# A two-layer state-space and attention kernel: prologue reordered, exponential's table loaded early, second projection put before the first decays

### What is the reference?

```python
mod = (silu(L0_c) @ L0_wmod).reshape(4, 6, 1, 256)       # shift, scale, gate, twice
h = layernorm(x) * (1 + ca) + sa
gate, x_in, B_in, C_in, dt_raw = h @ Wz, h @ Wx, h @ WB, h @ WC, h @ Wdt
xBC = silu(causal_conv4(concat(x_in, B_in, C_in)) + conv_b)
dt = softplus(dt_raw + dt_bias);  dA = exp(dt * -exp(A_log))
# per head, over 256 positions:
state = dA_t * state + dt_t * x_t * B_t;   y_t = state @ C_t
g = (y + D * x) * silu(gate)
x = x + ga * (rmsnorm(g) * norm_w) @ Wout
...                                                       # mixture of experts; layer 1
```

### Which lines change?

The prologue, four parts:

- The modulation rows of layer 0 are made in two stages: shift and scale (`mod_shift`) are stored and loaded back first, the rest and the gate rows later. Layer 1's products have banks of their own, and its rows are finished in the second block.
- The chain that makes `dt` and the cumulative sums moves from the first block to the second, with the first two projections in front of the sums on TensorE, and the first convolution between them on VectorE. The stores and loads of the decays move there too.
- The split of the first group's weights on ScalarE goes in front of the norm's copies; each projection waits for its own part of the weights.
- The negative sign of a pattern is put into a small tile on VectorE, so that GpSimd copies the pattern instead of multiplying it.

The step, two parts: the projection `project(i+1, 1)` goes in front of `decays(i, 0)` (with `out_proj(i-1, 0)` and `project(i+1, 3)` moved up as well), and ScalarE does an exponential of one column at the end of a step, which loads the exponential's table there.

```diff
@@ first block, sync @@
-                sp.wait_ge(mod_chain, MC)
-                sp.dma_start(rows[0], mrow[:, 0]).then_inc(st_mod, 16)
+                sp.wait_ge(mod_chain, 2)
+                sp.dma_start(rows[0, :, 0:2 * D], mrow[:, 0, 0:2 * D]).then_inc(st_mod, 16)
                 sp.wait_ge(st_mod, 16)
                 load_shift_scale(sp, 0)
+                sp.wait_ge(mod_chain, MC)
+                sp.dma_start(rows[0, :, 2 * D:6 * D], mrow[:, 0, 2 * D:6 * D]).then_inc(st_mod, 16)
+                sp.wait_ge(st_mod, 32)
                 load_gate(sp, 0)
-                sp.wait_ge(act_cum, 2)
...
-                load_decay(sp, 0)
-                load_decay(sp, 1)
-                sp.wait_ge(mod_chain, 2 * MC)
-                sp.dma_start(rows[1], mrow[:, 1]).then_inc(st_mod, 16)
-                sp.wait_ge(st_mod, 32)
@@ first block, vector @@
-                mod_final(dve, 0)
                 dve.wait_ge(ld_x, 16)
                 for t in range(NT):
                     norm_stats(0, t)
-                norm_dve(dve, 0)
+                norm_dve(dve, 0, lambda: mod_shift(dve, 0), lambda: mod_rest(dve, 0))
...
+                mod_gate(dve, 0)
@@ second block, tensor @@
+                project(0, 0)
+                project(0, 1)
                 pe.wait_ge(dve_setup, 3)
...
+                for k_ in range(2, 5):
+                    project(0, k_)
+                pe.wait_ge(act_cum, 2)
+                pe.wait_ge(dve_cum, 2)
+                pe.wait_ge(mod_chain, MC + 5)
                 for i in range(STEPS):
...
+                    if more:
+                        project(i + 1, 1)
                     decays(i, 0)
                     decays(i, 1)
-                    if more:
-                        project(i + 1, 1)
+                    if i:
+                        out_proj(i - 1, 0)
                     decays(i, 2)
                     decays(i, 3)
                     if more:
                         project(i + 1, 2)
-                    if i:
-                        out_proj(i - 1, 0)
+                        project(i + 1, 3)
                     decays(i, 4)
-                    if more:
-                        project(i + 1, 3)
                     scan(i, 0)
@@ second block, scalar @@
+                    if more:
+                        tap(i + 1, 1)
                     exps(i, 0)
                     exps(i, 1)
-                    if more:
-                        tap(i + 1, 1)
                     exps(i, 2)
...
                         gate(i + 1, 1)
+                        nc.scalar.activation(std[:, 0:1], ones[:, 0:1], ACT.Exp)
                     if i % B == 0 and i // B + 1 < GROUPS:
                         split_hi(act, i // B + 1)
@@ second block, vector @@
...
+                conv_rest(0, 0)
                 for th in range(2):
                     dve.wait_ge(act_cum, th + 1)
...
-                mod_final(dve, 1)
+                conv_rest(0, 1)
+                conv_rest(0, 2)
+                mod_shift(dve, 1)
+                mod_rest(dve, 1)
+                mod_gate(dve, 1)
```

More of the change, by code:

```diff
@@ L128, in norm_stats, with norm_dve @@
             nc.vector.bn_stats(stats[:, t, :], x[:, t, :]).then_inc(norm_chain, 1)
-        def norm_dve(dve, n, meanwhile=None):
+        def norm_dve(dve, n, meanwhile=None, later=None):
             n0 = n * NC
@@ L144, in norm_dve @@
                                            op0=ALU.mult, op1=ALU.mult).then_inc(norm_chain, 1)
+            if later:
+                later()
             dve.wait_ge(ld_ss, 16 * (n + 1))
@@ L227, in build @@
         acc = take(3, 2, S)
-        mbuf = take(3, 3, 4 * P)
         xtok = take(2, GC)
         xd = take(2, GC)
+        behind = take(1).offset % ARENA
+        mbuf = take(3, 3, 4 * P)
         gm = take(2, 3 * P)
@@ L253, in build @@
         wmod = take_t(2, KD, 6 * D)
-        mrow = take_t(2, 6 * D, parts=B)
-        cum_a, cum_b = (wmod[:, 0, k, 0:NT * P] for k in range(KD))
         wdt = take_t(KD, HEADS)
-        tmp = [take_t(NT * HEADS) for _ in range(7)]
         dt_t = take_t(NT * P, parts=HEADS)
@@ L265, in build @@
         c_raw = take_t(2, D, parts=B)
-        mscr = take_t(2, D, parts=B)
+        pick = take_t(HG + 2, parts=CM)
+        early_end = take_t(1).offset % ARENA
+        take_t = carver()
+        take_t(behind)
+        tmp = [take_t(NT * HEADS) for _ in range(7)]
         la = take_t(NT, HEADS)
         lac = take_t(NT, 2, HEADS)
-        pick = take_t(HG + 2, parts=CM)
+        cum_a = take_t(NT * P)
+        cum_b = take_t(NT * P)
+        assert take_t(1).offset % ARENA >= early_end
+        mrow = take_t(2, 6 * D, parts=B)
+        mscr = take_t(2, D, parts=B)
         (ld_x, ld_const, ld_mod, ld_row, ld_conv, act_cs, dt_chain, act_exp, pe_dt, pe_cum, act_cum,
@@ L319, in split_lo, with mod_shift, mod_rest @@
                                         ALU.subtract).then_inc(pool_wlo, 1)
[L321 to L328, removed]
+        mod_bank = ((bank[2], bank[3], bank[7]), (bank[4], bank[5], bank[6]))
+        dt_bank = (bank[2], bank[3])
+        dtT_bank = bank[7]
+        def mod_shift(dve, layer):
+            row, b0 = mrow[:, layer], mod_bank[layer][0]
+            dve.wait_ge(pe_mod, 2 * layer + 1)
             nc.vector.tensor_copy(row[:, 0:D], b0[0:B, 0:D]).then_inc(mod_chain, 1)
             nc.vector.tensor_scalar(row[:, D:2 * D], b0[0:B, D:2 * D], 1.0, None, ALU.add).then_inc(mod_chain, 1)
+        def mod_rest(dve, layer):
+            row, (_, b1, b2) = mrow[:, layer], mod_bank[layer]
+            dve.wait_ge(pe_mod, 2 * layer + 2)
             nc.vector.tensor_copy(row[:, 2 * D:4 * D], b1[0:B, :]).then_inc(mod_chain, 1)
@@ L333, in mod_final, with mod_gate @@
             nc.vector.tensor_copy(row[:, 5 * D:6 * D], b2[0:B, D:2 * D]).then_inc(mod_chain, 1)
-            g = row.rearrange("b (s r d) -> b s r d", s=2, r=3)[:, :, 2, :]
+        def mod_gate(dve, layer):
+            g = mrow[:, layer].rearrange("b (s r d) -> b s r d", s=2, r=3)[:, :, 2, :]
             n0 = MC * layer
@@ L390, in _ @@
                 norm_act(act, 0)
+                split_hi(act, 0)
                 act.wait_ge(ld_row, 48)
@@ L398, in _ @@
                 nc.scalar.activation(a_log, a_log, ACT.Exp).then_inc(act_exp, 1)
[L399 to L404, removed]
             @block.gpsimd
@@ L408, in _ @@
                 pool.wait_ge(ld_const, 16)
-                pool.wait_ge(dve_pick, 3)
+                pool.wait_ge(dve_pick, 4)
                 def pattern(i, n):
-                    nc.gpsimd.tensor_scalar(c_rows[0:CM, i], bc(pick[:, 0:HG].unsqueeze(1).unsqueeze(3), [CM, 2, HG, P]), -1.0, None,
-                                            ALU.mult).then_inc(pool_c, 1)
+                    nc.gpsimd.tensor_copy(c_rows[0:CM, i], bc(pick[:, 0:HG].unsqueeze(1).unsqueeze(3),
+                                                              [CM, 2, HG, P])).then_inc(pool_c, 1)
                     pool.wait_ge(pool_c, n + 1)
@@ L462, in mod_products @@
                             c0 = (layer * KD + k) * B
-                            last = nc.tensor.matmul(mod_bank[n][0:B, :], cs[:, c0:c0 + B],
+                            last = nc.tensor.matmul(mod_bank[layer][n][0:B, :], cs[:, c0:c0 + B],
                                                     wmod[:, layer, k, n * 512:(n + 1) * 512], start=k == 0, stop=k == KD - 1)
-                    last.then_inc(pe_mod, 1)
+                        if n != 1:
+                            last.then_inc(pe_mod, 1)
                 mod_products(0)
                 pe.wait_ge(ld_mod1, 16)
-                pe.wait_ge(mod_chain, 5)
                 mod_products(1)
@@ L472, in _ @@
                 pe.wait_ge(dve_wdt, 1)
+                pe.wait_ge(mod_chain, 5)
                 for th in range(2):
@@ L481, in _ @@
                 for t in range(NT):
-                    last = nc.tensor.transpose(bank[5][:, t * HEADS:(t + 1) * HEADS], dt_t[:, t * P:(t + 1) * P],
+                    last = nc.tensor.transpose(dtT_bank[:, t * HEADS:(t + 1) * HEADS], dt_t[:, t * P:(t + 1) * P],
                                                ident[0:HEADS, 0:HEADS])
                 last.then_inc(pe_dt, 1)
[L485 to L493, removed]
             @block.vector
@@ L503, in _ @@
                                         AX, ALU.add).then_inc(dve_pick, 1)
+                dve.wait_ge(dve_pick, 1)
+                nc.vector.tensor_scalar(pick[:, 0:HG], pick[:, 0:HG], -1.0, None, ALU.mult).then_inc(dve_pick, 1)
                 for s_ in range(2):
@@ L506, in _ @@
                                             ident[0:CM, 33 + 2 * s_:34 + 2 * s_], ALU.add).then_inc(dve_pick, 1)
-                dve.wait_ge(ld_row, 48)
-                nc.vector.tensor_scalar(a_log, a_log, 88.0, None, ALU.min).then_inc(dve_alog, 1)
-                mod_final(dve, 0)
                 dve.wait_ge(ld_x, 16)
@@ L513, in _ @@
                     norm_stats(0, t)
```

(116 more changed lines are left out.)

### What did one profiled run look like?

How to read it: one execution, slowest core, us unless ns; L and a number is a source line. 1 busy time by engine, 2 the same in 40 slices (tenths; PEclk the granted TensorE clock), 3 DMA queues, 4 the chain that set the end, 5 groups by cost and what they waited for, 6 DMA issues and landing times. The chain is left out here.

```text
span 1368.6 us, 20564 instructions
## 1 busy us (share of the span) xinstructions
PE 1191.0 (87%) x7361; PEld 986.0 (72%) x7361; DVE 858.4 (63%) x2012; ACT 674.1 (49%) x1299; POOL 417.2 (30%) x355
## 2 busy tenths in 40 slices
PE   5238999999999999999995789999599998699997
PEld 1137887888888788878884567888487877488886
DVE  4736677667766776776674465553756666455555
ACT  1317667776777677677662323221355355431211
POOL 5302535353353536345435210000413233200001
PEclk9569999999999999999998799999787777799999
DMA  6120101001010101000002602200300000500000
GB/s 222 41 74 3 44 6 57 5 21 44 3 59 6 58 5 38 26 3 21 6 3 77 159 1 64 64 1 1 112 0 1 1 1 1 174 4 1 1 0 31
DMA packets 49100, 49.34 MB, mean 36 GB/s; under 512 B 4311, under 2 KB 41903, under 8 KB 48999
## 3 DMA queue, kind: packets, MB, share of 16 engines
q1 hardware_dynamic: 48999, 48.03, 11.7%
HBM read 45.87 MB, written 2.15 MB: 35 GB/s over the span
## 5 line engine op out<-in xcount | busy, mean ns | idle before, releaser
L190 PE MATMUL bank<-hT_hi,halves 128*128 128x256 f32 (+4 forms) x820 | 270.6, 330 | 20.6 <-PEq L346 14.3
L873 DVE SCALAR_TENSOR_TENSOR arena<-bank,arena 128x255 f32<-128x255 f32 (+2 forms) x576 | 233.1, 476 | 82.6 <-ACT arena L748 82.6
L191 PE MATMUL bank<-hT_lo,halves 128*128 128x256 f32 (+4 forms) x820 | 255.4, 311 | 0.0
L192 PE MATMUL bank<-hT_hi,halves 128*128 128x256 f32 (+4 forms) x820 | 255.2, 311 | 0.0
L190 PEld LDWEIGHTS bank<-hT_hi,halves 128*128 128x128 f32 (+3 forms) x820 | 155.9, 190 | 41.2 <-issue 21.5
L191 PEld LDWEIGHTS bank<-hT_lo,halves 128*128 128x128 f32 (+3 forms) x820 | 155.9, 190 | 14.6 <-issue 1.8
L768 ACT ACTIVATE bank<-bank 128x512 f32<-128x512 f32 x192 | 108.8, 581 | 112.9 <-PE bank L657 112.2
L192 PEld LDWEIGHTS bank<-hT_hi,halves 128*128 128x128 f32 (+3 forms) x820 | 155.6, 190 | 11.2 <-issue 2.5
L887 DVE TENSOR_TENSOR arena<-bank,arena 128x512 f32<-128x512 f32 x192 | 126.9, 689 | 24.3 <-ACT bank L768 16.4
L748 ACT ACTIVATE arena<-bank,arena 128x256 f32<-128x256 f32 x192 | 98.1, 563 | 82.9 <-PE bank L192 82.9
L686 PE MATMUL bank<-arena 128*128 128x256 f32 x512 | 122.5, 383 | 3.5 <-POOL arena L831 3.5
(11 more groups left out here) (258 smaller groups left out, 2234.3 us busy)
## 6 DMA issues: line engine op xcount, KB each, us to landing
arena<-in_L_attn_Wx SPq DMA_DIRECT2D x8, 512.0 KB, 3.6
arena<-in_L_attn_Wz SPq DMA_DIRECT2D x8, 512.0 KB, 4.9
arena<-in_L_attn_Wout SPq DMA_DIRECT2D x8, 512.0 KB, 3.8
mod<-mod_rows SPq DMA_DIRECT2D x4, 1024.0 KB, 4.7
arena<-in_L_wmod SPq DMA_DIRECT2D x2, 1536.0 KB, 10.2
arena<-in_L_ffn_w_gate SPq DMA_DIRECT2D x4, 704.0 KB
arena<-in_L_ffn_w_up SPq DMA_DIRECT2D x4, 704.0 KB
arena<-in_L_ffn_w_down SPq DMA_DIRECT2D x4, 704.0 KB
```

The source lines that it names most:

```text
L190: nc.tensor.matmul(out, left[0], right[0], start=first, stop=False)
L191: nc.tensor.matmul(out, left[0], right[1], start=False, stop=False)
L192: return nc.tensor.matmul(out, left[1], right[0], start=False, stop=last)
L873: nc.vector.scalar_tensor_tensor(out=acc[:, p_, m % 2, sh:], in0=pair_of(i, p_)[:, (m % 2) * S:(m % 2 + 1) * S - sh], scalar=conv_w[:, ct, ...
```

### How fast was the old version?

| what | value |
|---|---|
| median of 3 runs | 1371.48 us (1370.05 to 1377.51) |
| the profiled execution: its own time / span | 1370.39 us / 1368.6 us |
| TensorE (PE) busy | 1191.0 us, 87% |
| VectorE (DVE) busy | 858.4 us, 63% |
| ScalarE (ACT) busy | 674.1 us, 49% |
| GpSimd (POOL) busy | 417.2 us, 30% |
| mean granted TensorE clock | 0.921 of full speed |

### Did it help?

Run time went down by 3.1%.

The median is 1329.62 us (1328.53 to 1334.73, 4 runs) against 1372.29 us before; the ratio is 0.9691, with a 95% interval of 0.9654 to 0.9729. The prediction was 39 us of gain, 1332 us; measured are 42.7 us. From the page of the new kernel, two lines: the busy times, and the group of the first matmul of every decay (L656 before).

A forecast was written before the change was run, and what follows sets the result against it. TensorE was taken to bound the 32-step loop, while before the loop it mostly waits. From 1371.5 us, 26 us for the prologue and 13 us net for the loop were subtracted, giving about 1332 us, range 1315 to 1347 us.

The forecast's parts named there:

- the loop's share: Loop of 32 steps: about 0.8 us from 24 steps, less up to 1 us in 7 split steps, net about 13 us.
- 26 us from the prologue, all on the path: Before the loop: first decays near 84 us instead of 110.12 us, about 26 us gained, nearly all on the path.
- The norm's multiplication was to start 5 us sooner and no more: Prologue: multiplication starting at 37.07 us comes about 5 us sooner, not more, as weights still occupy the DMA queues.
- About 31 us of idle time as the most that the loop could give: Long loop, 110 to 690 us: TensorE busy 549.12 of 580 us, so at most about 31 us can be won.
- 0.8 us from each ordinary step: Loop step: second projection fills TensorE's 0.85 us wait for copies, table loads a step earlier; about 0.8 us from 24 steps.
- Up to 1 us given back by each split step: 7 steps with a weight split: load ahead of the split delays the next convolution, giving up to 1 us back each.
- The other side, 46 us lost if the load stood on the path in every step: Loop: early load and dummy exponential on the path cost 31 times 1.5 us, some 1391 us; slower by over 0.5%: 0.03.

### Why the prediction came close, and where its reasons failed

The main cause: the first projections and convolutions no longer wait for the end of a block that held the whole chain of step sizes and sums. With the step's old order and no early load of the exponential's table, the new prologue alone took 1344.93 us, 27.3 us less than before. With the block's end put back behind that chain, and everything else new, the kernel took 1345.59 us, 16 us more than the new kernel's 1329.62 us, and TensorE again stood 14.25 us at that end; in the traces the loop then began 18.3 us later. The second cause is the loop, 15.3 us (1344.93 to 1329.62 us; 14.4 us in the traces), and its two changes work only together. The forecast of 1332 us was 2.4 us off, but part of that is luck: the loop's share was worked out from a wait that ordinary steps don't have in that size.

- **26 us from the prologue, all on the path: right in sum, the parts off.** The first decays came 27.8 us sooner (82.30 against 110.12 us). The norm's multiplication was to start 5 us sooner and no more, since weights fill the DMA queues: it started 6.0 us sooner, and the store of the rows, issued at 18.34 us, let the load follow only at 26.17 us, where the one before took from 30.18 to 32.24 us. But I let the chain of step sizes start those 5 us sooner too. It started 2.9 us sooner (52.06 to 49.14 us), for VectorE waits 2.58 us there for the block's end, which comes only when the sync engine has stored the gate rows (issued at 46.59 us) and issued their load (48.33 us). And the chain was 2.4 us shorter (18.20 to 15.80 us), as the split of the weights on GpSimd no longer runs beside it: two of its operations went from 2.45 to 0.43 and from 1.10 to 0.69 us. The two missed terms nearly cancel, which is luck.
- **About 31 us of idle time as the most that the loop could give: right.** From the second step to the last, TensorE's idle time went from 29.24 to 19.45 us. These steps became 15.5 us shorter, more than the 9.8 us that the idle time shrank by; the other 5.7 us are recorded busy time (563.29 to 557.58 us) with as many matmuls at the same granted clock of 1.00. The first matmul of every decay went from a mean of 491 to 449 ns. That short waits hide in its record is my reading, and not shown.
- **0.8 us from each ordinary step, by the second projection filling the 0.85 us that TensorE waited for ScalarE's copies: right in size** (19.61 to 18.85 us) **by luck, wrong in the reason.** That wait stood in a step right behind a weight split. In an ordinary step TensorE waited at most 0.15 us for the copies and 0.62 to 0.65 us for VectorE's first masked product (a decay times the product of C and B), a wait that I had not named. The moved projection covers the first, and the first half of the output projection, moved in front of the third decay, covers the second; that their sum is near 0.85 us is chance. This share-out is read from the traces, as no run moved the one without the other. Nor did I see that the new order and the early load depend on each other. With the new prologue in all four, the new order without the early load took 1360.2 us, the early load in the old order 1361.75 us, neither 1344.93 us, and both 1329.62 us. Moving the second tap (ScalarE's part of the second convolution) ahead of the exponentials pushes them back, and a table load behind it then costs more than the fill brings: all steps took 20.2 us. In the old order the masked product waited for VectorE's first convolution and not for the exponential, so that an earlier exponential gave ordinary steps nothing (19.60 us) and the load ahead of a split made split steps 1.5 to 2.6 us longer: 1.5 us by TensorE's wait, and in six of seven steps the rest at a lower granted clock (0.92 to 0.93 over the step).
- **Up to 1 us given back by each split step: right in direction, too large.** It is 0.29 us (20.30 to 20.59 us), which fits the projection in front of the decays covering most of the delay: TensorE waits 0.94 us for the copies there, and 2.36 us with the load in the old order. A loss that the sum lacked is the first step's: it has no early load in front of it and took 1.1 us more (18.14 to 19.27 us).
- **The other side, 46 us lost if the load stood on the path in every step: did not come**, as the load found room. ScalarE had 1.69 us of waiting ahead of the first tap of an ordinary step; with a load of 1.28 us and an exponential of one column of 0.20 us in it, 0.18 us is left.

The price of the load is read from the trace: 1.28 us, with the exponential 0.01 us behind it (448.18 plus 1.28, then 449.47 us). The Trainium skill, on the page "ScalarE: Activation LUTs", section "What ACT_TABLE_LOAD costs", gives 1283 ns for the load, which agrees, and a drain of 1380 ns more, which this trace does not show; the steps without the early load were longer by 1.37 us, about the load alone. By its 2.66 us the load would not have fitted into the 1.69 us.

The load can be early because the taps and copies that run between it and the exponentials need no other: none stands between 619.26 and 624.81 us. The Trainium skill says so on the same page, section "Table sets: the hidden batching unit": cheap functions such as copy and identity are in every set. The trace agrees.

### What carries over to other kernels?

A block end is a wait for the slowest engine's last instruction: look at what the engines behind it could do already, and move the end ahead of a long chain on one engine. Take the size of a wait from the kind of step that it is counted for: here a step behind a weight split showed 0.85 us where ordinary ones had 0.15 us. Two moves in a tightly coupled loop need not be worth the sum of their parts: before moving a table load or a matmul group, see in the trace which of the waits at the next joint ends last, and for whom the other one leaves room. Work put into an idle gap must fit into it in the longest step too, as the weight split here shows.

### What did the runs show of the hardware that was not expected?

The same stage behind the loop ran at another clock. A window of 10 us in the new kernel's profiled execution, with the granted clock as the third number from the right:

```profile
766.70:776.70 10.00, 9.49 (x23) 7.01 (x22) 9.59 (x40) 1.12 (x3) 1.38 (x1) 0.50 0.00 0
```

The same window in the kernel before, counted from the last C-B product:

```profile
810.00:820.00 10.00, 9.37 (x39) 6.66 (x38) 10.00 (x40) 1.70 (x4) 1.93 (x1) 1.00 0.00 0
```

With nearly the same busy time TensorE was granted 0.50 of full speed (1.2 GHz) in one execution and 1.00 (2.4 GHz) in the other, and did 23 matmuls instead of 39. In the 10 us ahead of this window TensorE was busy 8.60 us in both. In all six profiled executions the part behind the loop goes with this window: with 1.00 there (the kernel before, and the one with the block's end put back) it took 648.8 and 648.2 us, with 0.50 (the other four) 655.6 to 656.4 us. That fits the new kernel's profiled execution being the slowest of its four (1334.73 against 1328.53 to 1330.06 us), and its mean granted clock is the lowest of them (0.922 against 0.929 to 0.931). So differences of a few us between these kernels' times can be this clock alone, and the traces' distances up to the last step are the safer measure. What makes the clock fall in one execution and not in another stays open.

A multiplication by a constant on VectorE took much longer while GpSimd worked. The same one of 128x512 numbers in the chain of step sizes, first before and then after (timeline):

```profile
59.89 2.45 DVE L537 TENSOR_SCALAR arena<-arena 128x512 f32<-128x512 f32 x1
```

```profile
56.57 0.43 DVE L911 TENSOR_SCALAR arena<-arena 128x512 f32<-128x512 f32 x1
```

Before, GpSimd subtracted weights from 55.15 to 62.06 us, and the multiplication ended 0.28 us behind that; in the new kernel GpSimd was idle. A smaller one of the kernel before, 4x512 numbers, shows the same: 3.72 us for layer 0, ending 0.28 us behind a GpSimd instruction, and 0.42 us for layer 1, with GpSimd idle. It does not hold for every VectorE instruction: the reciprocal in the chain took 3.35 us beside GpSimd's subtractions and without them. The Trainium skill says on the page "GPSIMD Engine Reference", section "1. Specifications", that GpSimd shares its SBUF interfaces with VectorE, with contention for some VectorE instructions. The trace fits that, with 2.45 against 0.43 us; that the interface is the cause is not shown by a run.
